# A causal attention block: the masks of the row maxima added by VectorE instead of TensorE, inverses and one projection in later slots

## The edit

The diagonal unit's mask product is gone from TensorE. VectorE adds a mask of 128 by 128 in fp32 (`mask_qk`) to the unit's last 128 columns and writes the sum to `m_diag`, reduces the columns before them apart (for the rows r > 0), and at the end of a chunk reduces `m_diag` of its four tiles in one instruction, ahead of the reduction over `m_part`, which has one column more. GpSimd makes the extra mask at the start. The inverses of the sums of chunks 1 and 2 go from slots 9 and 15 to 10 and 16 (those of chunks 3 and 0 stay at 3 and 5), and the projection of chunk 2 goes from slot 10 to 11.

```diff
--- before.py
+++ after.py
@@ -111,11 +111,12 @@
 
 
 
-PROJECT = {0: (0, 1), 6: (1, 1), 10: (2, 1), 16: (3, 1)}
+PROJECT = {0: (0, 1), 6: (1, 1), 11: (2, 1), 16: (3, 1)}
 OUTPUT = {5: (3, -1), 7: (0, 0), 12: (1, 0), 19: (2, 0)}
 
 
 V_HIGH, V_LOW = 15, (16, 18)
+INVERT = {3: (3, -1), 5: (0, 0), 10: (1, 0), 16: (2, 0)}
 DONE = {PAIR0[c + 1] + 2: (c, 0) for c in range(NC)}
 
 
@@ -190,7 +191,9 @@
         oh = sb("oh", [P, 2, CH], F32R)
         l_rows = sb("l_rows", [P, 2, CH])
         scaled = sb("scaled", [P, CH])
-        m_part = sb("m_part", [P, TPC, NC])
+        m_part = sb("m_part", [P, TPC, NC + 1])
+        m_diag = sb("m_diag", [P, TPC, P])
+        mask_qk = sb("mask_qk", [P, P])
         m_max = sb("m_max", [P, 32])
         m_turn = sb("m_turn", [P, 32])
         l_inv = sb("l_inv", [P, CH // 32])
@@ -220,7 +223,7 @@
         names = """loaded_w_qkv loaded_w_o loaded_x loaded_positions identity_made masks_made ones_beside_v_made
             rows_beside_qk_made sum_cleared maxima_cleared setup_turned setup_high_ready setup_low_ready v_projected
             v_copied v_high_ready v_low_ready qk_projected qk_positioned qk_high_ready qk_low_ready
-            max_operands_moved score_operands_moved max_scores_ready tile_max_ready row_max_ready row_max_turned
+            max_operands_moved score_operands_moved max_scores_ready tile_max_ready diagonal_max_ready row_max_ready row_max_turned
             max_row_moved scores_ready probs_ready probs_high_ready probs_low_ready pv_done
             head_out_high_ready head_out_low_ready sums_turned sums_inverted inverse_turned
             output_projected output_scaled output_added""".split()
@@ -304,13 +307,16 @@
                                pattern=[[-1, P]], channel_multiplier=1).then_inc(S["identity_made"], 1)
             pool.memset(ident_b[:], 0.0).then_inc(S["masks_made"], 1)
             pool.memset(mask_kq[:], 0.0).then_inc(S["masks_made"], 1)
-            pool.wait_ge(S["masks_made"], 2)
+            pool.memset(mask_qk[:], 0.0).then_inc(S["masks_made"], 1)
+            pool.wait_ge(S["masks_made"], 3)
+            pool.affine_select(out=mask_qk[:], in_=mask_qk[:], compare_op=ALU.is_ge, fill=NEG, base=0,
+                               pattern=[[-1, P]], channel_multiplier=1).then_inc(S["masks_made"], 1)
             pool.affine_select(out=ident_b[:], in_=ident_b[:], compare_op=ALU.not_equal, fill=1.0, base=0,
                                pattern=[[-1, P]], channel_multiplier=1).then_inc(S["masks_made"], 1)
 
             pool.affine_select(out=mask_kq[:], in_=mask_kq[:], compare_op=ALU.is_ge, fill=NEG, base=-P,
                                pattern=[[1, 2 * P]], channel_multiplier=-1).then_inc(S["masks_made"], 1)
-            pool.wait_ge(S["masks_made"], 4)
+            pool.wait_ge(S["masks_made"], 6)
             pool.memset(q2[D:P, :].bitcast(F32), 0.0).then_inc(S["rows_beside_qk_made"], 1)
             pool.memset(k2[D:P, :, :].bitcast(F32), 0.0).then_inc(S["rows_beside_qk_made"], 1)
             pool.wait_ge(S["rows_beside_qk_made"], 2)
@@ -392,7 +398,9 @@
 
             dve.memset(acc[:], 0.0).then_inc(S["sum_cleared"], 1)
             dve.memset(m_max[:], 0.0).then_inc(S["maxima_cleared"], 1)
-            dve.wait_ge(S["maxima_cleared"], 1)
+            dve.memset(m_part[:], NEG).then_inc(S["maxima_cleared"], 1)
+            dve.wait_ge(S["maxima_cleared"], 2)
+            dve.wait_ge(S["masks_made"], 6)
 
             def section(h):
                 for p in range(NP):
@@ -410,7 +418,7 @@
                         wait(dve, S["max_operands_moved"], 64 * n)
                         wait(dve, S["score_operands_moved"], 32 * n)
                         dve.tensor_tensor(qk_lo, projected_ps(of, c), qk_hi, ALU.subtract).then_inc(S["qk_low_ready"], 1)
-                    for c, of in due(DONE, p, 1, h):
+                    for c, of in due(INVERT, p, 0, h):
                         n = of * NC + c
                         dve.wait_ge(S["sums_turned"], n + 1)
                         wait(dve, S["inverse_turned"], n)
@@ -424,12 +432,20 @@
                         if u == UNIT0[c]:
                             wait(dve, S["row_max_ready"], of * NC + c)
                         dve.wait_ge(S["max_scores_ready"], of * NU + u + 1)
-                        dve.tensor_reduce(m_part[:, r, j:j + 1], max_ps[:, u % 2, 0:width], AX.X, ALU.max).then_inc(S["tile_max_ready"], 1)
+                        if j < c:
+                            dve.tensor_reduce(m_part[:, r, 2 + j:3 + j], max_ps[:, u % 2, :], AX.X, ALU.max).then_inc(S["tile_max_ready"], 1)
+                        elif r == 0:
+                            dve.tensor_tensor(m_diag[:, r, :], max_ps[:, u % 2, 0:P], mask_qk[:], ALU.add).then_inc(S["tile_max_ready"], 1)
+                        else:
+                            dve.tensor_tensor(m_diag[:, r, :], max_ps[:, u % 2, width - P:width], mask_qk[:], ALU.add)
+                            dve.tensor_reduce(m_part[:, r, 1:2], max_ps[:, u % 2, 0:width - P], AX.X, ALU.max).then_inc(S["tile_max_ready"], 1)
                         if u + 1 == UNIT0[c + 1]:
                             n = of * NC + c
                             dve.wait_ge(S["tile_max_ready"], of * NU + u + 1)
+                            dve.tensor_reduce(m_part[:, :, 0], m_diag[:], AX.X, ALU.max).then_inc(S["diagonal_max_ready"], 1)
+                            dve.wait_ge(S["diagonal_max_ready"], n + 1)
                             wait(dve, S["row_max_turned"], n)
-                            dve.tensor_reduce(m_max[:, 0:TPC], m_part[:, :, 0:c + 1], AX.X, ALU.max, negate=True).then_inc(S["row_max_ready"], 1)
+                            dve.tensor_reduce(m_max[:, 0:TPC], m_part[:, :, 0:c + 2], AX.X, ALU.max, negate=True).then_inc(S["row_max_ready"], 1)
                             dve.wait_ge(S["row_max_ready"], n + 1)
                             wait(dve, S["max_row_moved"], 64 * n)
                             dve.transpose(m_turn[:], m_max[:]).then_inc(S["row_max_turned"], 1)
@@ -500,9 +516,7 @@
                 n = max(width, 2 * P)
                 ks = slice(j * CH, j * CH + n)
                 tile = q_place(h, c) + r * P
-                last = pe.matmul(max_ps[:, u % 2, 0:n], q1[:, tile:tile + P], k1[:, h % 2, ks], start=True, stop=(j < c))
-                if j == c:
-                    last = pe.matmul(max_ps[:, u % 2, width - P:width], mask_kq[:, P:2 * P], ident_b[:], start=False, stop=True)
+                last = pe.matmul(max_ps[:, u % 2, 0:n], q1[:, tile:tile + P], k1[:, h % 2, ks], start=True, stop=True)
                 last.then_inc(S["max_scores_ready"], 1)
 
             def output(h, c):
@@ -583,7 +597,7 @@
                     if p < 2 and h > 0:
                         pv_pair(h - 1, NP - 2 + p)
 
-            pe.wait_ge(S["masks_made"], 4)
+            pe.wait_ge(S["masks_made"], 6)
             section(-1)
             pe.wait_ge(S["ones_beside_v_made"], 2)
             pe.wait_ge(S["rows_beside_qk_made"], 3)
```

## The computation

```python
qkv = jnp.einsum('bte,fe->btf', x, Wqkv)          # q, k, v: 8 heads x 64
q, k = q + pe, k + pe
scores = einsum('bhtd,bhsd->bhts', q, k) / sqrt(64)
scores = where(causal, scores, -inf)
probs = softmax(scores, axis=-1)                   # needs each row's maximum
out = einsum('bhts,bhsd->bhtd', probs, v)          # then Wo, residual, layer norm
```

## The kernel as it stood

| | us | share of the span |
|---|---|---|
| median of three runs (700.24 to 702.72) | 702.21 | |
| the profiled execution, its own time | 701.03 | |
| its span | 699.3 | |
| TensorE, products busy | 646.9 | 93% |
| VectorE busy | 497.7 | 71% |
| ScalarE busy | 448.8 | 64% |
| GpSimd busy | 500.3 | 72% |

### Its profile

The page is one execution under the profiler, slowest core; times in us unless marked ns, Lnnn a source line. Parts: engine busy times, 40 slices in busy tenths (PEclk is TensorE's granted clock), DMA queues, the critical chain, the costliest instruction groups (busy, mean ns, idle before and its releaser), DMA issues. The chain is left out here.

```text
span 699.3 us, 10129 instructions
## 1 busy us (share of the span) xinstructions
PE 646.9 (93%) x3215; PEld 494.5 (71%) x3215; DVE 497.7 (71%) x1048; ACT 448.8 (64%) x626; POOL 500.3 (72%) x289
## 2 busy tenths in 40 slices
PE   4889999999999999999999999999797899989883
PEld 4557777777777777877777777776586687667661
DVE  3577678777876866867877786682287878776684
ACT  3437676677676766667677667676456477657561
POOL 7007888888987888889888798889753347567660
PEclk9989999999999999999999999999988899999996
DMA  7432322222212321232122322106000000000001
GB/s 195 99 83 62 75 47 47 52 69 62 47 45 58 79 48 45 47 85 53 45 47 59 78 47 46 46 1 176 22 2 1 0 1 1 1 15 1 15 0 30
DMA packets 27460, 33.75 MB, mean 48 GB/s; under 512 B 6897, under 2 KB 13842, under 8 KB 27282
## 3 DMA queue, kind: packets, MB, share of 16 engines
q1 hardware_dynamic: 27410, 33.14, 19.8%
HBM read 6.84 MB, written 1.05 MB: 11 GB/s over the span
## 5 line engine op out<-in xcount | busy, mean ns | idle before, releaser
L333 POOL TENSOR_TENSOR probs_l<-probs,probs_h 128x1024 fp32r<-128x1024 f32 (+1 forms) x160 | 347.4, 2185 | 103.4 <-ACT probs_h L373 57.3
L427 DVE TENSOR_REDUCE m_part<-max_ps 128x1 f32<-128x512 f32 (+2 forms) x320 | 180.0, 601 | 86.2 <-PE max_ps L503 65.1
L370 ACT ACTIVATE probs<-scores 128x1024 f32<-128x1024 f32 (+1 forms) x160 | 150.5, 940 | 126.9 <-PE scores L531 67.4
L563 PE MATMUL out_ps<-probs_h,v 128*128 128x512 f32 (+5 forms) x640 | 186.1, 374 | 2.1 <-POOL probs_l L333 2.1
L373 ACT ACTIVATE probs_h<-scores 128x1024 fp32r<-128x1024 f32 (+1 forms) x160 | 149.7, 936 | 0.0
L530 PE MATMUL scores<-q,k 128*128 128x512 f32 (+1 forms) x320 | 122.7, 384 | 0.0
L832 POOL TENSOR_TENSOR hid_lo<-hid,hid_hi 128x512 fp32r<-128x512 f32 x64 | 84.0, 1317 | 53.8 <-ACT hid_hi L912 41.1
L531 PE MATMUL scores<-q,k 128*128 128x512 f32 (+1 forms) x320 | 116.8, 365 | 0.0
L563 PE MATMUL out_ps<-probs_l,v 128*128 128x512 f32 (+1 forms) x320 | 116.4, 364 | 0.0
L563 PEld LDWEIGHTS out_ps<-probs_h,v 128*128 128x128 f32 (+1 forms) x640 | 95.7, 163 | 23.9 <-POOL probs_l L333 5.8
L503 PE MATMUL max_ps<-k,q 128*128 128x512 f32 (+2 forms) x320 | 103.2, 398 | 6.2 <-DVE m_part L427 5.9
(11 more groups left out here) (195 smaller groups left out, 979.8 us busy)
## 6 DMA issues: line engine op xcount, KB each, us to landing
k<-qk SPq DMA_DIRECT2D x96, 128.0 KB, 2.3
q<-qk SPq DMA_DIRECT2D x96, 128.0 KB, 2.3
q<-m_turn SPq DMA_DIRECT2D x128, 0.5 KB
v_all<-L_ffn_ew SPq DMA_DIRECT2D x2, 768.0 KB, 8.1
pos<-positions SPq DMA_DIRECT2D x1, 1024.0 KB, 6.8
out<-v_all SPq DMA_DIRECT2D x4, 256.0 KB, 2.3
acc<-L_attn_Wqkv SPq DMA_DIRECT2D x2, 256.0 KB, 4.0
v_all<-L_attn_Wo SPq DMA_DIRECT2D x2, 256.0 KB, 6.5
```

The source lines that it names most:

```text
L333: pool.tensor_tensor(probs_l[:, p % 2, :, lo:CH], probs[:, p % 2, :, lo:CH], probs_h[:, n % 3, :, lo:CH], ALU.subtract).then_inc(S["probs_ ...
L370: act.activation(probs[:, p % 2, :, lo:CH], scores[:, p % 2, :, lo:CH], ACT.Exp, scale=D ** -0.5).then_inc(S["probs_ready"], 1)
L427: dve.tensor_reduce(m_part[:, r, j:j + 1], max_ps[:, u % 2, 0:width], AX.X, ALU.max).then_inc(S["tile_max_ready"], 1)
L563: last = pe.matmul(o_ps(h, c)[0:rows, lo:CH], v, pr, start=(p == PAIR0[c] and j == 0 and k == 0), stop=(p == PAIR0[c + 1] - 1 and j == 1 a ...
```

## A guess before measuring

It took TensorE, busy 50.00 of 50 us, to set the pace while VectorE keeps up. 702 - 14 (mask products) + 4 (2 lead-in, 2 bursts) = 692 us, 8 times in 10 within 684 to 701.

## On the chip

About level: a run takes 0.43% less time than it did.

| | before | after |
|---|---|---|
| median, us | 702.86 (14 runs, 700.24 to 704.6) | 699.77 (14 runs, 697.9 to 701.76) |
| the profiled execution's span, us | 699.3 | 696.7 |

The ratio is 0.9957 (95% interval 0.9942 to 0.9971): 3 us less, where 10 were forecast.

A forecast was written before the change was run, and what follows sets the result against it.

The forecast's parts named there:

- a mask product's price: TensorE's queue in steady attention: each removed mask product costs about 0.12 us, less than its row's 0.23.
- 2 us for bursts: VectorE at chunk ends, over 4 us of work in a slot of some 2.8: 2 us charged to the time.
- TensorE's relief: Steady attention: 118 of the 128 removed mask products, those outside the first lead-in, take 14 us off.
- the lead-in: First head, before the steady state, where no score products hide VectorE's work: 2 us charged.
- The strongest counter-case I named: Chunk-end bursts or the nearer projection stall TensorE 2.5 us a head, 20 us in all: about 708 us; slower had 0.09.
- the shares: Steady stretch: VectorE goes from about 77% to some 87% busy, still under TensorE, which sets the pace.
- my own 4.6 us a head: VectorE's added reductions and waits at the chunks: 1.15 us for each of 32 chunks, 37 us in all.
- The moved slots: Moving the inverses and a projection to other slots changes no work; no time was charged.
- A projection nearer to its first maximum: Counter-case alternative: the projection, now a slot nearer its first maximum, stalls TensorE 2.5 us a head, to about 708 us.

## Afterwards

### Why the forecast of 692 us was wrong in its size

**The main cause of the small gain is VectorE's program order at one place in each head.** Behind a chunk's last maximum it works through the chunk's end, the projection's addition, 0.67 us of idle time while ScalarE makes the projection's high part, and the subtraction, before it reduces the two units on which TensorE's next maxima wait. (A slot is one of the 20 steps of a head, with one pair of key tiles each.) The added work made that chain 0.78 us longer. TensorE's slot 2 grew from 2.60 to 3.30 us in place of shrinking by 0.13. With the subtraction put behind the two reductions and nothing else changed, slot 2 fell to 2.65 us and the kernel took 694.51 us, against 699.77 with the change and 702.86 before: 5.3 of the 8.0 us that VectorE's added work cost in all (with no masks anywhere and the inverses and the projection in their new slots the kernel took 691.73 us).

**What was right: a mask product's price.** I had read 0.12 us a product from the starts of the products round two of them, 2 us a head. With the mask products left out, and put nowhere, the slots that had one or two and met no new wait lost 0.10 to 0.16 us a product, and the kernel took 691.1 us.

**What was wrong: 2 us for bursts.** The sum took 14 us off for TensorE's relief and gave back 2 for bursts, in which VectorE falls behind at chunk ends, and 2 for the lead-in, the part ahead of the first score product. Measured, VectorE's added work gave back 0.98 us in each steady head (56.71 us, against 55.73 with the same slots and no masks anywhere) and 8.0 us in the whole kernel (699.77 against 691.73). Some 0.5 us of that lie in the lead-in, so the burst term was some 7.5 us: mis-sized almost four times over. The relief was too large as well: 11.1 to 11.8 us (691.73 and 691.1 us without masks, in the new and the old slots) where 14 were forecast. Slot by slot, a steady head lost 2.0 us with its masks and got 1.5 back: 0.83 in slot 2 (3.30 for 2.60 less its mask's 0.13), some 0.37 in slots 4, 5 and 7, also on VectorE, and 0.28 in slot 15, on GpSimd. The 0.5 us kept make 3.5 us in seven heads; the second to eighth heads of the profiles, up to the last slot of the eighth, went from 392.2 to 388.9 us. The strongest counter-case I named, 2.5 us of stalls in each head, had the mechanism; the added work's stalls were 1.0 us a head, three quarters of them behind one of the four chunk ends.

**Why the shares misled.** I had argued that VectorE, at 77% and then some 87% (my own 4.6 us a head give 85%), stays under TensorE. It stayed: 75% and 82% of a head, with 3.57 us of added work, less than the 4.6 I had counted. VectorE even waits for TensorE's maxima much more than TensorE for it; the waits of VectorE from 100 to 450 us (us in all, times, longest), before (69.0 us) and then after (43.5 us):

```profile
...
DVE m_part L427 <- PE max_ps L503: 51.7, 44, 1.9
DVE m_part L427 <- PE max_ps L505: 17.3, 19, 1.5
...
```

```profile
...
DVE m_part L436 <- PE max_ps L519: 38.4, 44, 1.7
...
DVE m_diag L440 <- PE max_ps L519: 5.1, 13, 0.6
...
```

Idle time in one slot didn't help in another here, where only two buffers lie between the engines. Nor does a busy share of 99% show the loss: TensorE is busy 56.36 of a head's 56.69 us in the kernel after, though its weight loads wait. The Trainium skill ("Perfetto Trace Analysis", Identifying the Most-Contended Engine) says that TensorE's matmul busy share is not a good measure of how close it is to roofline, the most that it could do, because pipelined instructions look smaller in the trace. The trace agrees that the share is a poor measure, with 1.5 us lost in 56.69 and 0.33 us shown idle, but here a product's row looks longer than its step (0.39 us for 0.23), not smaller.

**TensorE's relief was not all to be had either.** Without masks anywhere a head fell by 1.47 of 2.0 us. One wait, 0.47 us ahead of a value product in slot 15 (0.24 before), is on GpSimd's `probs_l`; the others, 0.15 to 0.23 us, are on VectorE. So 0.5 us a head of the forecast gain was never there at this order of the other engines, and 0.98 went to the added work.

**The moved slots.** I had said that moving the inverses and the projection changes no work. Alone they change no steady head (57.22 us for 57.20) and not the time (702.74 us). But with the masks on VectorE and the old slots the kernel took 703.33 us: the moves kept 0.66 us a head from being lost, most of it (0.51) in slot 16, whose maxima wait for two reductions of slot 15 that would stand behind the inverse. The change gains at all because of them. A projection nearer to its first maximum, which I had feared, cost nothing in a steady head, but did once, in the lead-in.

**The lead-in.** I had charged 2 us there, for VectorE's work. From the first maximum to the first score product pass 21.94 us before and 23.90 after, so the amount was about right, but most of it isn't VectorE's masks. The ninth maximum starts 10.69 to 10.70 us after the first in the three kernels that keep the old slots, and 12.14 to 12.41 us after it in the five with the new ones. In the kernel before with the new slots alone, whose VectorE work is that of before, it is 12.38 us, and the ninth maximum's weight load waits 1.57 us for VectorE (0.28 in the kernel before):

```profile
...
36.42 0.52 PEld L504 LDWEIGHTS max_ps<-k,q 128*128 128x128 f32 x2 [1.57 <-DVE m_part L428]
...
```

No inverse is due yet in the lead-in, so the moved projection costs about 1.5 us there, where I had put nothing for the moves. The added masks cost about 0.7 us more with the old slots (22.68 us for 21.94). These are single profiles, one of each kernel, and so small an amount doesn't stand out from the spread of the times.

**What stays open** is how much more of the 0.37 us in slots 4, 5 and 7 another order would give back, and why GpSimd's `probs_l` comes later in slot 15 once the masks are gone: neither was tried.

### What to carry to other kernels

When work goes from a full engine to one with idle time, lay the receiving engine's program order against the giver's next waits, slot by slot, and take the slack from the nearest consumer of each buffer, not from the share of busy time. Look for an instruction at the head of an in-order queue that waits for a third engine: putting ready work ahead of it gave 5.3 us here and cost nothing. And price the relief by itself, with the work put nowhere: it shows which engine comes next, here GpSimd in one slot.

### What the runs showed of the hardware

A 128-column bf16 product between fp32 products costs about twice its share of columns: 0.04 us to the next start, and then 0.08 to 0.09 us more in the step of the product behind it (0.31 for 0.23), 0.126 us in all as the mean of the fourteen in slots of a head that met no new wait. By the steps of 256 and 512 columns (0.12 and 0.23 us) 128 columns would be some 0.06 us, an estimate. A weight load that had to wait costs about 0.1 us beyond its wait: the step behind a 256-column maximum was 0.22 us in place of 0.12 in slot 2 of the kernel after, and 0.23 in its slot 4. The Trainium skill ("TensorE: Matmul & The Clock Gate", LDWEIGHTS step of Step-by-step: what each phase is for) says that TensorE's queue lets weight loads run ahead of products under way; in these traces a load normally starts about one product's step ahead of its product, and one that waited (282.29) did not, which fits the 0.1 us.
